# Routing the tokens of a mixture-of-experts layer in three groups instead of two, with 17 + 22 expert tiles instead of 9 + 30

**Profiler page.** How to read it: one execution, slowest core, us unless ns; L and a number is a source line. 1 busy time by engine, 2 the same in 40 slices (tenths; PEclk the granted TensorE clock), 3 DMA queues, 4 the chain that set the end, 5 groups by cost and what they waited for, 6 DMA issues and landing times.

```text
span 530.4 us, 9547 instructions
## 1 busy us (share of the span) xinstructions
PE 475.4 (90%) x3210; PEld 418.9 (79%) x3210; DVE 323.0 (61%) x826; ACT 214.5 (40%) x546; POOL 224.9 (42%) x191
## 2 busy tenths in 40 slices
PE   3999999999999999998897799899997886899943
PEld 2699999994899999985687667699797865678822
DVE  5965672575546762486655578735547567387735
ACT  1670000653440002456466266743622223367621
POOL 2605774900007770732325135704237067447650
PEclk9999999999999999998998699999999887999995
DMA  8998004000000003212000000000041212322125
GB/s 302 309 303 279 7 1 150 0 1 1 0 1 2 1 1 106 96 39 88 1 1 1 1 2 0 1 2 1 1 177 55 58 42 68 90 78 69 42 48 203
DMA packets 19182, 34.89 MB, mean 66 GB/s; under 512 B 5250, under 2 KB 14596, under 8 KB 18496
## 3 DMA queue, kind: packets, MB, share of 16 engines
q1 hardware_dynamic: 14528, 28.05, 16.7%
q0 software_dynamic: 2336, 4.46, 2.5%
q10 hardware_dynamic: 2272, 1.77, 1.0%
HBM read 28.97 MB, written 16.45 MB: 86 GB/s over the span
## 4 chain that ended last, share of the span: by engine, by line
PE 75%; DVE 10%; ACT 5%; issue 3%; DMA 2%; POOL 2%; DVEq 1%; POOLq 0%; SPq 0%; ACTq 0%
PE bank L788 20%; PE bank L751 4%; PE bank L887 4%; PE bank L889 3%; PE bank L888 3%; PE bank L757 3%; PE bank L851 3%; PE bank L1092 3%; PE bank L825 3%; PE bank L735 3%; PE bank L1244 3%; PE bank L1107 2%; PE bank L801 2%; PE bank L776 2%; PE bank L1235 1%
## 5 line engine op out<-in xcount | busy, mean ns | idle before, releaser
L571 POOL TENSOR_TENSOR ring<-band,pw 128x640 f32<-128x640 f32 x54 | 85.0, 1601 | 108.9 <-PE bank L788 91.6
L788 PE MATMUL bank<-ring,G 128*128 128x128 f32 x960 | 107.5, 275 | 0.0
L788 PEld LDWEIGHTS bank<-ring,G 128*128 128x128 f32 x960 | 107.4, 192 | 0.0
L571 DVE TENSOR_TENSOR ring<-band,pw 128x640 f32<-128x640 f32 x42 | 58.5, 1426 | 12.5 <-PE bank L788 12.5
L700 POOL DMA_INDIRECT y_hbm<-ys,y_row x39 | 38.7, 991 | 27.3 <-ACT ys L1600 14.9
L684 POOL DMA_INDIRECT rows_hbm<-xn_tm,slot x32 | 31.3, 979 | 40.9 <-DVE slot L2105 31.8
L1285 ACT ACTIVATE A<-bank 128x512 f32<-128x512 f32 x12 | 7.2, 598 | 92.0 <-PE bank L788 92.0
L2245 DVE TENSOR_TENSOR hb<-bank,b 128x512 f32<-128x512 f32 x39 | 26.9, 690 | 13.8 <-PE bank L889 10.4
L1584 ACT ACTIVATE sil<-hb 128x256 f32<-128x256 f32 x39 | 16.3, 418 | 32.8 <-DVE hb L2245 32.7
L1643 DVE COPY A<-bank 128x512 f32<-128x512 f32 x12 | 8.3, 692 | 34.8 <-PE bank L788 34.8
L651 POOL TENSOR_TENSOR xl<-xnT,xh 128x512 fp32r<-128x512 f32 x8 | 10.7, 1340 | 34.2 <-ACT xh L1285 34.2
(11 more groups left out here) (300 smaller groups left out, 1115.4 us busy)
## 6 DMA issues: line engine op xcount, KB each, us to landing
rows_hbm<-in_pad SPq DMA_DIRECT2D x16, 651.8 KB, 16.9
rows<-rows_hbm SPq DMA_DIRECT2D x39, 66.0 KB, 2.0
W1r<-in_W SPq DMA_DIRECT2D x8, 256.0 KB, 2.8
b<-in_b SPq DMA_DIRECT2D x1, 2048.0 KB, 8.8
band<-in_band SPq DMA_DIRECT2D x4, 480.0 KB, 8.1
band<-in_band SPq DMA_DIRECT2D x1, 1920.0 KB, 7.6
W<-in_W SPq DMA_DIRECT2D x1, 1024.0 KB, 4.8
y_in<-y_hbm SPq DMA_DIRECT2D x4, 256.0 KB, 7.0
```

The source lines that it names most:

```text
L571: return eng.tensor_tensor(ring[:, (layer * NG + g) % RING].rearrange("p k (c w) -> p k c w", c=GC), band[:, g].unsqueeze(2).to_broadcast( ...
L788: ins = pe.matmul(p[:, i * P:(i + 1) * P], G[:, g, kh * B:kh * B + P], ring[:, (layer * NG + g) % RING, kh], start=(kh == 0), stop=(kh == ...
```

**Starting point.**

| what | value |
|---|---|
| three runs | 529.76, 532.28, 537.39 us |
| median | 532.28 us |
| the profiled execution's own time, and its span | 532.19 us, 530.4 us |
| mean granted TensorE clock | 0.958 |
| busy TensorE, VectorE, ScalarE, GpSimd | 475.4, 323.0, 214.5, 224.9 us |
| selection of the second half, 13 operations of VectorE | 418.83 to 421.96 us |
| VectorE places the tiles of the second stretch | 438.52 to 444.70 us |
| last result scatter begins; results loaded from | 511.58 us; 513.74 us |

**Task.**

```python
def _L3_ffn_ref(x, Wg, bg, W1, b1, W2, b2):      # D=128, DFF=256, E=8, K=2
    logits = jnp.einsum('bsd,de->bse', x, Wg) + bg
    topk_vals, topk_idx = jax.lax.top_k(logits, K)
    topk_w = jax.nn.softmax(topk_vals, axis=-1)
    one_hot = jax.nn.one_hot(topk_idx, n_experts, dtype=x.dtype)
    weights_per_expert = jnp.einsum('bske,bsk->bse', one_hot, topk_w)
    h = jnp.einsum('bsd,edf->bsef', x, W1) + b1
    a, g = jnp.split(h, 2, axis=-1)
    act = jax.nn.silu(a) * g
    expert_out = jnp.einsum('bsef,efd->bsed', act, W2) + b2
    return jnp.einsum('bse,bsed->bsd', weights_per_expert, expert_out)
...
t = t + _L3_attn_ref(_ln_t(t), ...)
t = t + _L3_ffn_ref(_ln_t(t), ...)
x = _from_tokens(t, x)
```

**Modification.** The tokens are routed in groups of eight, four and four tiles. The first stretch has 17 expert tiles and is placed when all three groups have been counted; it waits for the 24 scatters of the first two groups. The second has 22 and waits for the last eight. Filler products of TensorE are moved, the rows' indices are computed in five portions instead of four, and at the end GpSimd adds the results of one segment and ScalarE copies out both halves of three.

```diff
-FULL = 2 * NTH - (E8 - 1)
+GROUPS = (range(0, NTH), range(NTH, NTH + TPS), range(NTH + TPS, NT))
+FULL = 2 * GROUPS[2][0] - (E8 - 1)
...
-INDEXED = (0, FULL, FULL + 8, FULL + 20, TILES)
+INDEXED = (0, 4, 12, FULL, FULL + 8, TILES)
... SyncE
-                        sp.wait_ge(rows_sent[stretch], 16 * 2 * NTH)
+                        sp.wait_ge(rows_sent[stretch], 16 * 2 * (GROUPS[2][0] if stretch == 0 else len(GROUPS[2])))
...
-                sp.wait_ge(fin_act, s + 1)
-                sp.wait_ge(fin_dve, s + 1)
+                sp.wait_ge(fin_act, 2 * s + 2 if s < NS - 1 else 2 * s + 1)
+                if s == NS - 1:
+                    sp.wait_ge(fin_dve, 1)
... GpSimd
+            def send_rows(r):
+
+                for t in GROUPS[r][::TPS]:
+                    wait(pool, normed(3, t // TPS))
+                pool.wait_ge(rows_weighted, r + 1)
+                pool.wait_ge(slotted, r + 1)
+                for k in range(2):
+                    for t in GROUPS[r]:
+                        pool.indirect_dma_start(rows_hbm, ..., xn_tm[:, t], ...).then_inc(rows_sent[r // 2], 16)
...
+            for r in range(3):
+                send_rows(r)
             for m in range(TILES):
                 send_y(m)
+            wait(pool, emptied(("cb", 1, 1)))
+            xs = X_tm[:, TPS:2 * TPS]
+            pool.wait_ge(y_in_sem[1][0], 16)
+            pool.tensor_tensor(xs, xs, y_in[1][:, 0], ALU.add).then_inc(first_added, 1)
+            pool.wait_ge(first_added, 1)
+            pool.wait_ge(y_in_sem[1][1], 16)
+            pool.tensor_tensor(xs, xs, y_in[1][:, 1], ALU.add).then_inc(y_added_pool, 1)
... TensorE
             rank(1)
+            rank(2, busy=9)
...
-                keep_busy(p, {0: 4, 3: 12}.get(q, 0))
+                keep_busy(p, 0 if q else 40)
...
-                keep_busy(p, {0: 3, 1: 2, 2: 2, FULL: 3}.get(m, 0))
+                keep_busy(p, {0: 3, 1: 2}.get(m, 0))
... ScalarE
-                key = ("F", s, 0)
-                wait(act, filled(key))
-                act.activation(fin[:, 2 * s]...)
+                for i in range(2 if s < NS - 1 else 1):
+                    key = ("F", s, i)
+                    wait(act, filled(key))
+                    act.activation(fin[:, 2 * s + i]...)
... VectorE
-            count_full_tiles()
             divided3(B - 2, denominators3(B - 2))
...
-            address_full_tiles()
...
-            for s in (2, 3):
-                shifted_logits(1, s, bg[:])
...
-            for s in (2, 3):
-                wait(dve, emptied(("lg", 1, s)))
+            shifted_logits(1, 2, bg[:])
+            wait(dve, emptied(("lg", 1, 2)))
             pick_first(1)
             pick_second(1)
             weigh(1)
+            shifted_logits(1, 3, bg[:])
+            wait(dve, emptied(("lg", 1, 3)))
+            pick_first(2)
             place_slots(1)
+            pick_second(2)
+            weigh(2)
+            place_slots(2)
+            count_full_tiles()
+            address_full_tiles()
             gathered_low(0)
...
-                    if m in (1, FULL + 1):
-                        index_rows(stretch)
+                    if m - 3 in INDEXED:
+                        index_rows(INDEXED.index(m - 3))
                     if m == 5:
                         place_other_tiles()
-                    if m in INDEXED[2:4]:
-                        index_rows(INDEXED.index(m))
...
-            for s in range(NS):
+            for s in (0, 2, 3):
                 add_y(s)
-                if s:
-                    finished(s - 1)
             finished(NS - 1)
```

More of the change, by code:

```diff
@@ L166, in psum_groups @@
     keys += [("OT3", 2), ("O3", B - 2), ("y3", 2), ("O3", B - 1), ("OT3", 3), ("y3", 3),
-             ("LT", 3, 2), ("lg", 1, 2), ("LT", 3, 3), ("lg", 1, 3), ("rank", 1)]
+             ("LT", 3, 2), ("lg", 1, 2), ("LT", 3, 3), ("lg", 1, 3), ("rank", 1), ("rank", 2)]
     for stretch, (first, end) in enumerate(PARTS):
@@ L298, in build @@
         token = at("token", 43504, NT)
-        picked = at("picked", 43520, 2, NTH, E8)
+        picked = at("picked", 43520, NT, E8)
         slots = at("slots", 43648, NTH, E8)
@@ L302, in build @@
         slot_f = at("slot_f", 43840, 2, NTH)
[L303 to L311, removed]
+        slot = at("slot", 43856, 2, NT, dtype=I32)
+        chosen_of = [at(f"chosen_of{i}", 43888 + 8 * i, E8) for i in range(3)]
+        share = at("share", 43912, E8)
+        whole = at("whole", 43920, E8)
+        ahead = at("ahead", 43928, E8)
+        behind = at("behind", 43936, E8)
+        taken = at("taken", 43944, E8)
+        known = at("known", 43952, E8)
+        region = [at(f"region{i}", 43960 + 8 * i, E8) for i in range(3)]
+        origin = at("origin", 43984, E8 + 1)
         tile_expert = at("tile_expert", 44000, TILES)
@@ L438, in build @@
         y_added = sem("y_added")
+        y_added_pool = sem("y_added_pool")
+        first_added = sem("first_y_added_pool")
         rows_hbm = nc.dram_tensor("rows_hbm", (SLOTS, ROW), F32, kind="Internal").ap()
@@ L680, in _ @@
             pool.tensor_copy(xn_tm[:, :, P], token).then_inc(tokens_numbered, 1)
[L682 to L693, removed]
+            def send_rows(r):
[5 more added lines that the diff above has]
+                    for t in GROUPS[r]:
+                        pool.indirect_dma_start(rows_hbm, bass.IndirectOffsetOnAxis(ap=slot[:, k, t:t + 1], axis=0),
+                                                xn_tm[:, t], None, bounds_check=SLOTS - 1,
+                                                oob_is_err=False).then_inc(rows_sent[r // 2], 16)
             def send_y(m):
@@ L891, in turn_weights @@
             def turn_weights(stage):
-                pe.wait_ge(gated, 3 if stage else 1)
+                pe.wait_ge(gated, 4 if stage else 1)
                 key = ("cT", stage)
@@ L1127, in project3, with rank @@
                 fills(ins, key)
-            def rank(g):
-                key = ("rank", g)
+            def rank(r, busy=0):
+                key = ("rank", r)
                 p = bank_for(key)
-                keep_busy(p, 9 * g)
-                pe.wait_ge(two_picked, g + 1)
+                keep_busy(p, busy)
+                pe.wait_ge(two_picked, r + 1)
                 pe.wait_ge(ones_laid, 1)
                 pe.wait_ge(dma["routing_consts"], 4 * 16)
[L1137 to L1143, removed]
+                n = len(GROUPS[r])
+                chosen = picked[:, GROUPS[r][0]:GROUPS[r][-1] + 1]
+                pe.matmul(p[:, 0:n * E8], before[:], chosen.rearrange("p t e -> p (t e)"), start=True, stop=False)
+                for t in range(n - 1):
+                    after = p[:, (t + 1) * E8:n * E8].rearrange("p (t e) -> p t e", e=E8)
+                    pe.matmul(after, ones[:], chosen[:, t].unsqueeze(1).to_broadcast([P, n - 1 - t, E8]),
+                              start=False, stop=(t == n - 2))
+                fills(pe.matmul(p[:, n * E8:2 * n * E8], ones[:], chosen.rearrange("p t e -> p (t e)"), start=True, stop=True), key)
             turn_normed(2, 0, busy=10)
@@ L1248, in turn_back @@
             def turn_back(s):
-                pe.wait_ge(y_added, s + 1)
+                if s == 1:
+                    pe.wait_ge(y_added_pool, 1)
+                else:
+                    pe.wait_ge(y_added, max(1, s))
                 for i in range(2):
@@ L1526, in turned_out3, with exp_gap @@
                 empties(copy(oT3[:, s * SEG:(s + 1) * SEG], ps(key)[:]), key)
-            def exp_gap(g):
-                act.wait_ge(shifted, 2 + g)
-                tiles = slice(NTH * g, NTH * g + NTH)
+            def exp_gap(r):
+                act.wait_ge(shifted, 2 + r)
+                tiles = slice(GROUPS[r][0], GROUPS[r][-1] + 1)
                 act.activation(sm[3][:, tiles], sm[2][:, tiles], ACT.Exp).then_inc(exped, 1)
@@ L1571, in _ @@
             exp_gap(1)
+            exp_gap(2)
             load_tables(SILU)
@@ L1602, in finished @@
             def finished(s):
-                key = ("F", s, 0)
-                wait(act, filled(key))
-                act.activation(fin[:, 2 * s].rearrange("p h w -> p w h"),
-                               ps(key)[:, 0:SP].rearrange("p (w h) -> p w h", w=WW), ACT.Copy).then_inc(fin_act, 1)
+                for i in range(2 if s < NS - 1 else 1):
+                    key = ("F", s, i)
+                    wait(act, filled(key))
+                    act.activation(fin[:, 2 * s + i].rearrange("p h w -> p w h"),
+                                   ps(key)[:, 0:SP].rearrange("p (w h) -> p w h", w=WW), ACT.Copy).then_inc(fin_act, 1)
             for stretch, (first, end) in enumerate(PARTS):
@@ L2043, in masked_contexts, with of_group @@
                                               fmask[:, 2 * i:2 * i + 2], ALU.mult), key)
[L2045 to L2057, removed]
+            def of_group(r):
+                return slice(GROUPS[r][0], GROUPS[r][-1] + 1)
@@ L2058, in pick_first, with spread, numbered @@
```

(65 more changed lines are left out.)

**Estimate beforehand.** The prediction took TensorE to bound the expert part from first tile to last, its 39 tiles (about 57 us) unchanged. Its terms summed as 11.5 - 4.5 - 1.2 - 0.5 - 1.4 = +3.9 us, so 536 us, range 529 to 542.

**Effect.** New time over old: 1.0211, so slower.

| kernel | median | runs | ratio to before, 95% interval |
|---|---|---|---|
| before, in the comparison with the change | 532.08 us | 529.76 to 537.39 | 1 |
| with the change | 542.12 us | 540.72 to 545.62 | 1.0211 [1.0171, 1.0251] |

A forecast was written before the change was run, and what follows sets the result against it.

The forecast's parts named there:

- The start, up to the transposes of the first rows: First stretch: seventeen tiles wait for the middle group's eight scatters, so transposes start near 437.5 instead of 425.88, +11.5 us.
- the gap: Between the two stretches: with seventeen tiles in front and no filler, the wait shrinks by about 4.5 us.
- the start at full clock: Start of the experts: now after 80 filler products, it runs at full clock, giving back 1.2 us.
- the smaller placing: VectorE's placing of the second stretch: 22 instead of 30 tiles, saving 0.5 us.
- VectorE's stall at the sixth tile: VectorE's 6 us stall at the sixth expert tile, claimed to stay, so nothing was given back for it.
- The end: End stage: VectorE loses two additions and three copies of 0.59 us, in part replaced by others' work, saving 1.4 us.
- The forecast's faster case: Expert tiles: longer first stretch absorbs VectorE's stall and drains run at full clock; another 10 us go, giving 526 us.

**Why the prediction was wrong.**

The main cause of the measured outcome is the start of the experts. With 17 full tiles in front, the first stretch waits until twelve token tiles are routed, scattered and loaded, where 9 tiles had waited for eight that were scattered long before. Counted from the third segment's logits, the first up-projection came 13.08 us behind them before and 25.32 us after, +12.2 us. With the tiles put back to 9 and 30, the three groups and the new end kept, it came after 14.26 us and the kernel took 530.69 us, level with before (0.9985 [0.9956, 1.0015]).

**The start, up to the transposes of the first rows, was forecast at +11.5 us and measured at +12.57** (10.52 us behind the logits before, 23.09 after). The size was nearly right. Its account was half right: it named the eight middle scatters and held that placing the tiles hides under them. In the changed kernel VectorE began the last operation of the placing at 429.16 us, and SyncE then read four row numbers into registers and stood ready only 0.2 us before the last of these scatters had landed. Two chains ended together. Without the scatters the first load came 1.4 us sooner and the time, 541.42 us, did not move measurably. With the placing moved up and the scatters kept, SyncE waited 6.6 us for them and the single execution took 546.01 us. With both done the load came 5.5 us sooner than in the changed kernel and the single execution took 537.83 us. The forecast had also put 2.4 us between the first load and the transposes; it took 3.85, since SyncE issues the four loads of a batch 0.5 us apart.

**What came back over the tiles was forecast at 6.2 us (4.5 for the gap, 1.2 for the start at full clock, 0.5 for the smaller placing) and measured at 1.6 us: 1.27 over the tiles, and 0.33 between the first transposes and the first up-projection, where the clock was full. This is the step that failed, above all its assumption that VectorE's stall at the sixth tile costs the same before and after.** The parts that the traces and runs show:

- At its sixth tile VectorE stops serving the experts and places the second stretch's tiles, of which the prediction said that "the 6 us stall of VectorE at the sixth tile stays". VectorE's own work for it did (6.2 us before, 5.5 after); what it cost did not. In the changed kernel it fell into the middle of the long first stretch. TensorE stood for 4.7 us and then ran 5 us at a granted clock of 0.50 with full tiles to compute. With the placing moved ahead of the first tile the kernel took 536.28 us and the tiles 66.04 instead of 71.91 us: the pause cost 5.9 us (7.0 us between the ninth and the seventeenth tile, less 1.2 us that the first eight steps took longer without it). Before, it fell at the end of the first stretch: TensorE stood for 4.9 us and ran at 0.50 from 446 to 450 us, but GpSimd was still scattering, and the next rows were not requested until 448.11 us. The fourth load of that batch was issued at 449.66, so with 2.0 us to land the rows were there at about 451.7, and TensorE, after its drain and its filler products, transposed them at 455.22. Without the pause drain and filler would have run in the wait for the rows. By that estimate, which was not tried, the pause cost before no more than 3.5 us, at least 2.4 us less than after.
- The gap between the stretches was forecast to shrink by 4.5 us. Taken alone it shrank by more: the tiles on its two sides are 8.22 us apart instead of 16.67. But the 16.67 us had held VectorE's pause, and this now stands apart, with 7.87 us between the ninth and the tenth tile. The steps at these two places (ninth to tenth and seventeenth to eighteenth tile) took 18.16 us together before and 16.09 after, 2.07 us less. In the 8.22 us there is no wait for rows, whose loads had been issued from 458.40 us on: the seventeenth tile's first product was at 471.09, the next rows were transposed at 477.10 behind the drain, and the eighteenth tile's first product came at 479.31.
- The second batch of rows used to be there. Now SyncE reads four more row numbers and issues four more loads behind the first batch. The second tile followed the first after 3.20 us instead of 1.60, and the first nine tiles took 13.43 us instead of 12.21, although the clock was full.

**The end was forecast at 1.4 us.** The changed kernel's trace shows 0.73 us, and the new end alone on the kernel before took 531.88 us beside 530.86 (1.0008 [0.9969, 1.0046]), so no gain is shown. VectorE was relieved, but it then waited for the loads of the results, as its timeline in the changed kernel shows:

```profile
526.59 0.69 DVE L2269 TENSOR_TENSOR X_tm<-X_tm,y_in 128x512 f32<-128x512 f32 x1 [5.72 <-DMA y_in<-y_hbm]
...
528.93 0.69 DVE L2271 TENSOR_TENSOR X_tm<-X_tm,y_in 128x512 f32<-128x512 f32 x1 [1.64 <-DMA y_in<-y_hbm]
...
530.75 0.69 DVE L2269 TENSOR_TENSOR X_tm<-X_tm,y_in 128x512 f32<-128x512 f32 x1 [1.13 <-DMA y_in<-y_hbm]
...
532.25 0.69 DVE L2271 TENSOR_TENSOR X_tm<-X_tm,y_in 128x512 f32<-128x512 f32 x1 [0.81 <-DMA y_in<-y_hbm]
```

The sum in place of 11.5 - 6.2 - 1.4 = +3.9 us is 12.57 - 1.60 - 0.73 = +10.2 us. Of the 6.3 us between the two, 4.6 are what did not come back, 1.1 the start and 0.7 the end. The forecast's faster case, in which the stall is absorbed, all drains run at full clock and "another 10 us go", did not come about; taking the stall out altogether was worth 5.9 us.

**What to carry to other kernels.**

A first portion that needs little runs while the rest is still being prepared, and making it larger moves its start by the preparation of what it now includes: here by 12.2 us, of which only 1.3 came back over the tiles. Before counting a pause as equal on both sides, ask what it overlaps in each. Laid over a wait for rows it cost by estimate no more than 3.5 us here; with work at hand it cost 5.9 us. Small serial work, like placing tiles, belongs in the time in which its engine waits anyway: moved there it brought 542.12 us down to 536.28 us.

**What the runs showed of the hardware.**

- Reading a number into a register took SyncE about 0.3 us, against 0.2 us for one of VectorE's small operations. The profile does not count it as busy, but the chain of the changed kernel shows SyncE's reads of row numbers (L550) 0.55 us apart and its row loads (L554) 0.52 us apart, so four rows take 2.2 us to read and 2.1 us to issue:

```profile
434.64 0.28 SPq L550
434.96 0.15 SPq L550
...
435.22 0.27 SPq L550
435.51 0.15 SPq L550
...
437.11 0.33 SPq L554
...
437.63 0.33 SPq L554
```

- The scatter's 0.98 us in the timeline is GpSimd's part alone; the chain has the rows landed 2.30 us after the start of the eighth scatter in the changed kernel, and 4.04 us after it in the kernel with the placing moved up. The Trainium skill, Perfetto Trace Analysis, section "DMA Instruction — SWDGE (GPSIMD)", says that the profiler's end of such an instruction is the end of descriptor generation and not of the data's movement; the trace agrees.
- After TensorE had stood for 4.69 us (to 457.82 us) its granted clock was 0.50 from 458 to 463 us, the 1.2 GHz level, although it was busy for all of these 5 us, and 0.99 in the 7 us that followed. In the kernel before it was 0.50 from 446 to 450 us, after TensorE had stood for 4.92 us. With the pause taken out it was 1.00 from 453 to 463 us, though 0.70 from 440 to 450, where the changed kernel had 1.00; why stays open.
